# Layer 1's attention in a two-layer transformer block: mask and gate bias moved to TensorE, gated input moved to GpSimd

## What was changed

TensorE adds the mask by a product of the identity with the mask tile, accumulated on the scores, and starts the gate's bank with a product of a row of ones and the bias (one row, 128 columns, read four times); four of the transposes of the identity that only keep TensorE busy go. ScalarE takes the tanh straight from PSUM. GpSimd makes alpha, x + xn and xn * alpha for four tiles at a time and subtracts. VectorE finishes a tile with one scalar_tensor_tensor and one addition, and no longer handles gate, bias or mask.

```diff
+            def base1(c):            # GpSimd, after its last inverse root of this stage
+                v = slice(4 * c, 4 * c + 4)
+                pool.wait_ge(alpha_tanh_ready, c + 1)
+                pool.tensor_scalar(alpha[:, v, :], alpha[:, v, :], 0.5, 0.5, ALU.mult, ALU.add).then_inc(alpha_ready, 1)
+                pool.wait_ge(hidden_norm_ready, 4 * c + 4)
+                pool.tensor_tensor(x_cur[:, v, :], x_cur[:, v, :], xn[:, v, :], ALU.add).then_inc(xn_added, 1)
+                pool.wait_ge(alpha_ready, c + 1)
+                pool.tensor_tensor(xb[:, v, :], xn[:, v, :], alpha[:, v, :], ALU.mult).then_inc(gated_xn_ready, 1)
+                pool.wait_ge(xn_added, c + 1)
+                pool.wait_ge(gated_xn_ready, c + 1)
+                pool.tensor_tensor(x_cur[:, v, :], x_cur[:, v, :], xb[:, v, :], ALU.subtract).then_inc(base1_ready, 1)
...
             def queries_and_gate(c):  # ScalarE
-                act.wait_ge(gate1_biased, c + 1)
-                v = alpha[:, 4 * c:4 * c + 4, :]
-                nc.scalar.activation(v, v, ACT.Tanh, scale=0.5).then_inc(alpha_tanh_ready, 1)
+                act.wait_ge(gate1_made, c + 1)
+                nc.scalar.activation(alpha[:, 4 * c:4 * c + 4, :], bank(4 + 2 * c).rearrange("p (t n) -> p t n", t=4),
+                                     ACT.Tanh, scale=0.5).then_inc(alpha_tanh_ready, 1)
...
-            def gate_bias(c):         # VectorE; called for both halves
-                dve.wait_ge(gate1_made, c + 1)
-                nc.vector.tensor_tensor(alpha[:, 4 * c:4 * c + 4, :], bank(4 + 2 * c).rearrange("p (t n) -> p t n", t=4),
-                                        rows1[:, 1, :].unsqueeze(1).broadcast_to([P, 4, D]), ALU.add).then_inc(gate1_biased, 1)
-                v = x_cur[:, 4 * c:4 * c + 4, :]
-                step(nc.vector.tensor_tensor(v, v, xn[:, 4 * c:4 * c + 4, :], ALU.add))
-            def alpha_half(c):
-                dve.wait_ge(alpha_tanh_ready, c + 1)
-                v = alpha[:, 4 * c:4 * c + 4, :]
-                step(nc.vector.tensor_scalar(v, v, 0.5, 0.5, ALU.mult, ALU.add))
...
             def max1(u):
-                diagonal = S_PS[u % 2][:, n - P:n]
-                link(nc.vector.tensor_tensor(diagonal, diagonal, causal[:, :], ALU.add))
...
             def finish1(u):
-                link(nc.vector.scalar_tensor_tensor(acc4[:, u, :], bank(6 + u % 2, 0, D), rden[:, u, :], xn[:, u, :],
-                                                    ALU.mult, ALU.subtract))
-                link(nc.vector.tensor_tensor(acc4[:, u, :], acc4[:, u, :], alpha[:, u, :], ALU.mult))
+                link(nc.vector.scalar_tensor_tensor(acc4[:, u, :], bank(6 + u % 2, 0, D), rden[:, u, :], alpha[:, u, :],
+                                                    ALU.mult, ALU.mult))
+                dve.wait_ge(base1_ready, u // 4 + 1)
                 nc.vector.tensor_tensor(x_cur[:, u, :], x_cur[:, u, :], acc4[:, u, :], ALU.add).then_inc(x1_ready, 1)
...
+            def gate_bias(c):         # TensorE
+                pe.wait_ge(rows1_loaded, 80)
+                mm(bank(4 + 2 * c).rearrange("p (t n) -> p t n", t=4), one_row[:, :],
+                   rows1[0:1, 1, :].unsqueeze(1).broadcast_to([1, 4, D]), start=True, stop=False, skip_group_check=True)
             def norms_T1(c):
-                    keep_clock(((14, 6), (4, 12))[c][w], 6 + w)
+                    if c == 0 and w:
+                        pe.wait_ge(setup1_copied, B + 4)
+                        gate_bias(0)
+                    keep_clock(((14, 2), (4, 12))[c][w], 6 + w)
             def gate_and_queries(c):
+                if c:
+                    gate_bias(c)
-                    last = mm(..., xT[:, t * P:(t + 1) * P], gwT[:, :], start=True, stop=True)
+                    last = mm(..., xT[:, t * P:(t + 1) * P], gwT[:, :], start=False, stop=True,
+                              skip_group_check=True)
             def scores1(u):
-                n = key_tiles(u) * P - SC
-                mm(sp[:, SC:SC + n], q1T[:, u * P:(u + 1) * P], normT[:, b * SQ:b * SQ + n], start=True, stop=True).then_inc(scores1_ready, 1)
+                n = key_tiles(u) * P
+                mm(sp[:, SC:n], q1T[:, u * P:(u + 1) * P], normT[:, b * SQ:b * SQ + n - SC], start=True, stop=False,
+                   skip_group_check=True)
+                mm(sp[:, n - P:n], ident[:, :], causal[:, :], start=False, stop=True, skip_group_check=True).then_inc(scores1_ready, 1)
```

More of the change, by code:

```diff
@@ L113, in transformer_program @@
         rb_row = sb("rb_row", [P, E])
+        one_row = sb("one_row", [1, P])
         qk1w = sb("qk1w", [P, 3, D])
@@ L213, in transformer_program @@
         inputs1T_made, inputs1T_copied = sems("inputs1T_made inputs1T_copied")
-        gate1_made, gate1_biased, alpha_tanh_ready, q1T_made, q1T_ready = sems(
-            "gate1_made gate1_biased alpha_tanh_ready q1T_made q1T_ready")
+        gate1_made, alpha_tanh_ready, alpha_ready, q1T_made, q1T_ready = sems(
+            "gate1_made alpha_tanh_ready alpha_ready q1T_made q1T_ready")
+        gated_xn_ready, xn_added, base1_ready = sems("gated_xn_ready xn_added base1_ready")
         scores1_ready, max1_ready, probs1_ready = sems("scores1_ready max1_ready probs1_ready")
@@ L407, in _ @@
                       allow_small_or_imprecise_dtypes=True).then_inc(const_ready, 1)
+            pool.memset(one_row[:, :], 1.0).then_inc(const_ready, 1)
             def rsqrt(dst, src, s):
@@ L496, in _ @@
             rsqrt_half(1, rms_var_ready, 2, rms_rstd_ready, rstd2, var2)
+            def base1(c):
[9 more added lines that the diff above has]
+                pool.tensor_tensor(x_cur[:, v, :], x_cur[:, v, :], xb[:, v, :], ALU.subtract).then_inc(base1_ready, 1)
+            base1(0)
+            base1(1)
             def low_weights(e):
@@ L1067, in _ @@
             summed_stats(5)
-            gate_bias(0)
             summed_stats(6)
@@ L1071, in _ @@
             half_variances(1, LN_EPS, hidden_var_ready)
-            alpha_half(0)
             rms(1)
@@ L1090, in finish1 @@
                 link(nc.vector.reciprocal(rden[:, u, :], den[:, u, :]))
+                dve.wait_ge(alpha_ready, u // 4 + 1)
                 dve.wait_ge(attended1_made, u + 1)
-                link(nc.vector.scalar_tensor_tensor(acc4[:, u, :], bank(6 + u % 2, 0, D), rden[:, u, :], xn[:, u, :],
-                                                    ALU.mult, ALU.subtract))
-                link(nc.vector.tensor_tensor(acc4[:, u, :], acc4[:, u, :], alpha[:, u, :], ALU.mult))
+                link(nc.vector.scalar_tensor_tensor(acc4[:, u, :], bank(6 + u % 2, 0, D), rden[:, u, :], alpha[:, u, :],
+                                                    ALU.mult, ALU.mult))
+                dve.wait_ge(base1_ready, u // 4 + 1)
                 nc.vector.tensor_tensor(x_cur[:, u, :], x_cur[:, u, :], acc4[:, u, :], ALU.add).then_inc(x1_ready, 1)
@@ L1106, in _ @@
             max1(1)
-            gate_bias(1)
-            alpha_half(1)
             settle()
@@ L1468, in gate_and_queries @@
                 pe.wait_ge(inputs1T_copied, 2 * c + 1)
-                if c == 0:
-                    pe.wait_ge(setup1_copied, B + 4)
+                if c:
+                    gate_bias(c)
                 for q in range(4):
                     t = 4 * c + q
-                    last = mm(bank(4 + 2 * c, q * D, (q + 1) * D), xT[:, t * P:(t + 1) * P], gwT[:, :], start=True, stop=True)
+                    last = mm(bank(4 + 2 * c, q * D, (q + 1) * D), xT[:, t * P:(t + 1) * P], gwT[:, :], start=False, stop=True,
+                              skip_group_check=True)
                 last.then_inc(gate1_made, 1)
@@ L1492, in probs_T1 @@
                     pe.wait_ge(q1T_ready, 1)
-                    pe.wait_ge(gate1_biased, 1)
+                    pe.wait_ge(alpha_tanh_ready, 1)
                 else:
@@ L1505, in attend1 @@
                 else:
-                    pe.wait_ge((gate1_biased, q1T_ready)[u], 2)
+                    pe.wait_ge((alpha_tanh_ready, q1T_ready)[u], 2)
                 for i in range(key_tiles(u)):
@@ L1510, in attend1 @@
                 last.then_inc(attended1_made, 1)
+            pe.wait_ge(const_ready, 7)
             for t in range(NT - 1):
```

## The computation

```python
x = x + _L0_xattn_ref(ctx_1024, _layernorm(x), ...)
x = x + _L0_ffn_ref(_layernorm(x), ...)
x = x + _L1_xattn_ref(_layernorm(x), ctx_1024, q_w, k_w, norm_w, gate_w, gate_b)   # the change acts here
x = x + _L1_ffn_ref(_layernorm(x), ...)

def _L1_xattn_ref(hidden_states, memory_state, q_w, k_w, norm_w, gate_w, gate_b):
    normed = _rmsnorm(hidden_states, norm_w)                    # hidden_states: (4, 256, 128) float32
    v_pool = jnp.concatenate([normed, memory_state], axis=1)    # memory_state: (4, 512, 128)
    q = jnp.einsum('bsh,oh->bso', normed, q_w)
    k = jnp.einsum('bth,oh->bto', v_pool, k_w)
    logits = jnp.einsum('bsd,btd->bst', q, k) * scale
    mask = jnp.concatenate([jnp.tril(jnp.ones((S, S), bool)), jnp.ones((S, K), bool)], axis=1)
    logits = jnp.where(mask[None], logits, -jnp.inf)
    attn = jax.nn.softmax(logits, axis=-1)
    h_tilde = jnp.einsum('bst,bth->bsh', attn, v_pool)
    alpha = jax.nn.sigmoid(jnp.einsum('bsh,oh->bso', hidden_states, gate_w) + gate_b)
    return (1.0 - alpha) * hidden_states + alpha * h_tilde
```

## Baseline

| | us |
|---|---|
| median of three runs | 518.54 |
| the profiled execution | 519.44 |
| its span | 517.5 |
| TensorE matmul busy | 476.7 (92%) |
| VectorE busy | 379.7 (73%) |
| ScalarE busy | 394.8 (76%) |
| GpSimd busy | 296.8 (57%) |

### Profiler output for the unedited kernel

The page is one execution under the profiler, slowest core; times in us unless marked ns, Lnnn a source line. Parts: engine busy times, 40 slices in busy tenths (PEclk is TensorE's granted clock), DMA queues, the critical chain, the costliest instruction groups (busy, mean ns, idle before and its releaser), DMA issues.

```text
span 517.5 us, 11526 instructions
## 1 busy us (share of the span) xinstructions
PE 476.7 (92%) x4065; PEld 357.9 (69%) x4065; DVE 379.7 (73%) x980; ACT 394.8 (76%) x768; POOL 296.8 (57%) x244
## 2 busy tenths in 40 slices
PE   7668989999999999988999999989899888999993
PEld 6346767777777777766777777785567664766773
DVE  4857656776776776765766777758977789899987
ACT  4898778998998998977898899934635658777772
POOL 4577556787887887877698798731730001251102
PEclk9699999999999999999999999997989999999998
DMA  7589899999998899999999999970000003334211
GB/s 191 143 135 200 164 218 200 186 193 182 196 192 195 186 201 192 193 186 218 204 193 182 179 196 193 198 190 0 2 1 1 1 2 81 84 90 96 42 22 43
DMA packets 252473, 72.06 MB, mean 139 GB/s; under 512 B 234256, under 2 KB 251008, under 8 KB 252416
## 3 DMA queue, kind: packets, MB, share of 16 engines
q1 hardware_dynamic: 250512, 70.67, 69.4%
q10 hardware_dynamic: 1904, 0.66, 0.5%
HBM read 12.58 MB, written 0.52 MB: 25 GB/s over the span
## 4 chain that ended last, share of the span: by engine, by line
PE 37%; DVE 10%; ACT 4%; issue 3%; DMA 2%; POOL 2%; DVEq 0%; ACTq 0%; POOLq 0%
PE ps L1291 7%; PE ps L1309 3%; PE ps L1311 3%; PE ps L1310 3%; DMA ptT<-phl 2%; PE ps L1562 2%; PE ps L1564 2%; PE ps L1563 2%; PE ps L1547 2%; PE ps L1549 2%; PE ps L1548 2%; PE ps L1509 1%; PE ps L1219 1%; DVE mid L1132 1%; DVE x_cur L1015 1%
## 5 line engine op out<-in xcount | busy, mean ns | idle before, releaser
L415 POOL TENSOR_TENSOR phl<-probs,phl 128x768 f16<-128x768 f32 x128 | 210.2, 1643 | 70.0 <-ACT phl L577 69.5
L869 DVE TENSOR_REDUCE neg_max<-ps 128x1 f32<-128x768 f32 x128 | 121.8, 952 | 42.0 <-PE ps L1291 41.0
L569 ACT ACTIVATE probs<-ps,neg_max 128x768 f32<-128x768 f32 x128 | 115.6, 903 | 7.8 <-DVE neg_max L869 3.0
L577 ACT CAST phl<-probs 128x768 f16<-128x768 f32 x128 | 106.5, 832 | 11.5 <-DMA ptT<-phl 7.6
L1291 PE MATMUL ps<-kv,qkh 128*128 128x512 f16 (+1 forms) x512 | 105.5, 329 | 7.3 <-ACT qkh L563 4.2
L1309 PE MATMUL ps<-ptT,kv 128*128 128x256 f16 x384 | 104.7, 273 | 3.9 <-issue 2.5
L1311 PE MATMUL ps<-ptT,kv 128*128 128x256 f16 x384 | 104.7, 273 | 0.0
L1310 PE MATMUL ps<-ptT,kv 128*128 128x256 f16 x384 | 104.7, 273 | 0.0
L1291 PEld LDWEIGHTS ps<-kv,qkh 128*128 128x128 f16 x512 | 46.8, 98 | 28.7 <-ACT qkh L563 7.3
L1291 PE MATMUL ps<-kv,qkl 128*128 128x512 f16 (+1 forms) x256 | 63.2, 329 | 0.0
L410 POOL TENSOR_TENSOR rstd<-var_e,minus_half 128x4 f32<-128x4 f32 (+2 forms) x14 | 14.4, 1027 | 78.1 <-DVE var_e L799 67.6
(11 more groups left out here) (199 smaller groups left out, 966.6 us busy)
## 6 DMA issues: line engine op xcount, KB each, us to landing
ptT<-phl SPq DMA_TRANSPOSE x128, 3.6
w_in_sb<-in_L_ffn_w_in SPq DMA_DIRECT2D x16, 128.0 KB, 2.9
mid<-in_L_ffn_w_out SPq DMA_DIRECT2D x16, 128.0 KB, 2.8
w1n<-in_L_ffn_w SPq DMA_DIRECT2D x8, 256.0 KB, 3.4
w2n<-in_L_ffn_w SPq DMA_DIRECT2D x8, 256.0 KB, 3.4
w<-in_L_xattn_Wkv SPq DMA_DIRECT2D x1, 896.0 KB, 5.8
ctx_sb<-in_ctx SPq DMA_DIRECT2D x3, 256.0 KB, 6.9
w<-in_L_xattn_Wq SPq DMA_DIRECT2D x1, 448.0 KB, 3.2
```

Source lines behind the costliest of these rows:

```text
L415: pool.tensor_tensor(lo, probs[:, j, :], hi, ALU.subtract).then_inc(probs_low_ready, 1)
L569: nc.scalar.activation(probs[:, j, :], S_PS[j][:, 0:NK], ACT.Exp, bias=neg_max[:, j:j + 1], accum_out=den[:, 2 * (n % 8) + j, :]).then_inc ...
L577: nc.scalar.copy(phl[:, n % 2, j, 0:NK], probs[:, j, :]).then_inc(probs_high_ready, 1)
L869: nc.vector.tensor_reduce(neg_max[:, j:j + 1], S_PS[j][:, 0:NK], op=ALU.max, axis=AX.X, negate=True).then_inc(max_ready, 1)
```

## Measured

The kernel now needs 0.87% more time.

| | before | after |
|---|---|---|
| median, us | 519.55 (12 runs) | 524.10 (12 runs, 520.06 to 528.00) |
| ratio to before | | 1.0087, 95% interval 1.0056 to 1.0118 |
| profiled execution, us | 519.44 | 523.95 |
| its span, us | 517.5 | 522.1 |
| TensorE busy, us | 476.7 | 482.0 |

The kernel is 0.9% slower: within 1%, but above the forecast range of 516.0 to 521.5 us. "The stage" is the stretch that the change edits, from the start of the first half's normalisation (373.00 us before, 374.65 us after) to the end of the last tile's sum (414.96 and 419.50 us). It is 2.9 us longer in the two traces. What comes behind it is the same. Ahead of it the traces are 1.65 us apart, in code that the change does not edit; of the 2.9 us the stage alone can be read here. The ratios, and the means further down, leave out three runs that were over 1.5% longer than the fastest of their kernel.

The account below looks back on a forecast made before the run. The prediction took TensorE to set the pace in the tile loop, and the last tiles to go by their own chain's latency. Its terms, +2.6 - 2.3 = +0.3 us, gave 518.8 us, 8 times in 10 between 516.0 and 521.5 us.

Parts of the forecast that it names:

- strongest way to slower: In the edited stretch: VectorE's relief gives nothing back and GpSimd holds up a finish; 2.6 plus about 3 us, 524.2 us.
- VectorE's relief: VectorE loses 0.31 us of mask and 0.30 us of multiplication per tile, 4.9 us in all, and both halves' gate work.
- That TensorE sets the pace in the tile loop, and VectorE's relief frees an idle engine: In the tile loop TensorE is busy 6.83 of 7.00 us, then all of 8.00; VectorE's lost work mostly frees a waiting engine.
- The first bias stands where TensorE waits for VectorE; I count nothing for it: At the first half's gate, the bias product replaces four clock transposes while TensorE waits for VectorE; counted as nothing.
- The second bias and the masks: In TensorE's packed stretch: second half's bias 0.9 us and eight masks 1.8 us, together 2.6 us added to the path.
- What is given back: On the path: last tile's multiplication 0.3 us, last tiles' maximum about 1 us, TensorE's small waits about 1 us; 2.3 us.
- GpSimd's passes cost nothing: Four GpSimd passes per half, 1.1 us each, 4.4 us per half, end before their first finish needs them: no cost.

## Looking back

### Why the prediction was wrong

The forecast was +0.3 us, 518.8 us in a range up to 521.5 us; measured were 524.1 us against 519.55 us, +0.9%. It put 0.91 on a difference within 1%, and that is where the time ended. The main cause of the slower time is the gate's bias, a product of 512 float32 columns per half, on TensorE, which sets the pace there; with it went four transposes that kept TensorE busy, and no run takes the two apart. With the bias left out, those four transposes back and all else of the change kept, the kernel was at 1.0011 times before (0.9988 to 1.0034), against 1.0087 for the change; with the kernel before and only the bias moved to TensorE, the four transposes dropped for it, it was at 1.0063 (1.0036 to 1.0090). The forecast's strongest way to slower was priced at 524.2 us, near the 524.1 us measured, but that is chance: it wanted VectorE's relief to give nothing back and GpSimd to hold up a finish, and neither happened.

- **That TensorE sets the pace in the tile loop, and VectorE's relief frees an idle engine: right.** After the change TensorE is busy 18.00 of 18.00 us in the loop and VectorE 13.07. VectorE's busy time fell by 4.4 us over the span, and the stage grew by 2.9 us.
- **"The first bias stands where TensorE waits for VectorE; I count nothing for it": this step failed.** At full clock it was nearly right. TensorE waited 0.37 us there before, and the four transposes that went took about 0.44 us (an estimate: five of them take 0.54 us elsewhere in the stage), which is almost room for the product. In the trace with the bias alone moved, where the clock held, the transposes behind it began 0.3 us later than before (3.16 us after the start of the stage against 2.84). In the profiled run of the change the bias took 2.07 us at the lower clock (0.50 of full speed, 1.2 GHz), against 1.12 us at full clock, and the transposes began 1.85 us later. So the term is 0.3 to 1.85 us as the clock has it, not nothing.
- **The second bias and the masks: the second bias was put too low.** It was put at 0.9 us, took 1.05 us of the chain, and made the work just before and behind it 0.1 us longer each: 1.24 us from start to start, in all four traces where that place ran at full clock. The 0.9 us is what a product of 128 rows costs there, 0.85 us. The masks were put at 1.8 us in all. Four of them lie between the value products of tiles 1 and 5, which came 0.5 us further apart, not 0.9: the rest took the place of short waits. Moving the mask back to VectorE gained nothing that can be told (1.0083 against 1.0087).
- **What is given back: a little too high.** The forecast had 2.3 us. Measured: 1.1 us in the tail, from the maxima that no longer queue and the missing multiplication; 0.4 us in the loop and 0.4 us between the value products of tiles 0 and 1; together 1.9 us.
- **"GpSimd's passes cost nothing": this step failed too, by less.** Their size was right: 0.62 + 1.27 + 1.27 + 1.40 = 4.6 us for the first half against 4.4 us forecast, and no finish waits for them. But they run while VectorE makes four products from two tensors in SBUF, which took 3.15 us instead of 1.13 us, and TensorE needs those products: it waited for them 0.3 us in the profiled run, 0.4, 1.2 and 1.3 us in three experiments and 1.43 us in one at full clock. With GpSimd's passes held back until the products are made they took 1.13 us again, and the time was at 1.0079 (1.0058 to 1.0100, five runs); with the passes on VectorE it was at 1.0043 (1.0020 to 1.0066, ten runs). By these two it is worth somewhere between 0.1 and 0.4%; the runs do not settle it. By the Trainium skill, GPSIMD Engine Reference, section Specifications, GpSimd's SBUF interfaces are shared with VectorE and contend with VectorE instructions that have two SBUF inputs; the trace agrees, 3.15 against 1.13 us for such products, while the row maximum ahead of them, with its one input in PSUM, kept its 0.82 us under the same passes.
- **The clock was left out of the sum.** The mean granted clock was 0.980 in the runs of the kernel before and 0.973 in those of the change, and within a kernel 0.01 of clock goes with 3.05 us. That is about 2.2 us of the 5.1 us between the means (4.5 us against the kernel before on the same chip). Whether the bias brings the lower clock is open: with the bias out the mean clock was 0.980, and 0.978 with GpSimd's passes later as well; but with the bias in and the passes later or on VectorE it was 0.978 too, and with products of 128 rows in place of one row 0.977. These means are uncertain by 0.001 to 0.002.

At full clock the account closes. The whole change, with the bias by products of 128 rows, took 42.4 us of stage, and the same without bias and with GpSimd's passes later 39.8 us. The 2.6 us are 1.6 us at the slowed products (the wait of 1.43 us and the late start behind it), 0.9 us at the second bias and 0.1 us that is left of the first. With one-row products the second bias would be 0.4 us dearer and the first 0.2 us, which makes about 43.0 us, an estimate. So with the clock held the slowed products cost a stage as much as the two biases; why removing the bias nevertheless brought back more of the kernel's time than moving GpSimd's passes is not shown.

### What to carry to other kernels

Before work goes from VectorE to TensorE, price every product at both levels of the granted clock where TensorE has just been idle, and add up the room against both: here a wait of 0.37 us and four dropped transposes, about 0.44 us, nearly held the product at full clock (1.12 us, 0.3 us late) and not at the lower (2.07 us, 1.85 us late). A broadcast addition of 0.69 us on VectorE is no load to remove by a TensorE product that costs 1.24 us when TensorE is the engine that is full. Work that goes to GpSimd belongs where VectorE is not reading two tensors from SBUF on somebody's path; a wait on a semaphore is enough to put it there.

### What the runs showed of the hardware

- The lower clock comes in spells after idle stretches of TensorE, and where a spell falls differs from run to run of nearly the same program. TensorE was idle for about 2 us ahead of the first transposes in every trace. In the kernel before the clock was 0.50 from 377 to 379 us and back at 1.00 at 381 us; in the changed kernel it was 0.50 from 377 to 381 us, with 0.61 in the next 2 us; in three of the other traces the stage had no spell at all, and in one of these it came 5 us after the stage, where the packed stretch lost 3.3 us to it. Rows of the changed kernel in stretches of 2 us:

```profile
373.00:375.00 2.00, 0.71 (x7) 0.47 (x5) 1.93 (x10) 0.80 (x3) 1.67 (x5) 1.00 0.00 0
375.00:377.00 2.00, 1.19 (x5) 0.86 (x5) 1.80 (x6) 1.46 (x6) 1.86 (x3) 0.68 0.00 0
377.00:379.00 2.00, 2.00 (x3) 0.50 (x4) 1.53 (x7) 0.55 (x1) 0.90 (x4) 0.50 0.00 0
379.00:381.00 2.00, 2.00 (x10) 2.00 (x11) 0.84 (x6) 0.56 (x1) 0.91 (x2) 0.50 0.00 0
381.00:383.00 2.00, 2.00 (x8) 1.24 (x6) 0.87 (x5) 0.03 (x1) 1.32 (x2) 0.61 0.00 0
```

- The Trainium skill, TensorE: Matmul & The Clock Gate, section What's actually happening, states that the same kernel shows a different number of slow products at its start from run to run. The runs here vary in the same way over the whole span: the change took 520.06 to 528.00 us with the mean clock between 0.982 and 0.967.
- A product of one row is no cheaper than one of 128 rows, and here it was dearer. The first bias, 512 columns, took 1.12 us in the timeline at full clock in either form; but the second, in the packed stretch, put off the work behind it by 1.24 us as one row (2.68 against 1.44 us in four traces) and by 0.85 us as 128 rows (2.29 us, one trace).
- GpSimd's passes of 128x512 float32 took 1.26 to 1.46 us with two tensor inputs and 0.61 or 0.62 us with one. One of VectorE's sums of 128x128, both inputs in SBUF, took 1.31 us under them and 0.29 us elsewhere.
